# First cross attention: the split of the query weights on ScalarE and VectorE instead of GpSimd

**Trace summary.** The page is one execution under the profiler, slowest core; times in us unless marked ns, Lnnn a source line. Parts: engine busy times, 40 slices in busy tenths (PEclk is TensorE's granted clock), DMA queues, the critical chain, the costliest instruction groups (busy, mean ns, idle before and its releaser), DMA issues. The chain is left out here.

```text
span 1944.0 us, 36892 instructions
## 1 busy us (share of the span) xinstructions
PE 1717.4 (88%) x12429; PEld 1480.3 (76%) x12430; DVE 1275.7 (66%) x3174; ACT 829.1 (43%) x1917; POOL 586.8 (30%) x679
## 2 busy tenths in 40 slices
PE   4999999998999899997799859899797799746998
PEld 3999999998999899995577658789554455446997
DVE  7888888887888778886566446455444588832332
ACT  3555555555555555553344124443232333411232
POOL 4222221222212222123233364455211456321111
PEclk8999999999999999998899959999799899958999
DMA  4121221211121122113000010000641400192110
GB/s 131 39 61 60 61 59 61 55 43 56 58 61 52 47 58 61 56 46 100 0 1 0 0 33 12 22 23 0 192 156 41 176 2 0 22 343 80 52 53 26
DMA packets 86049, 116.54 MB, mean 60 GB/s; under 512 B 10332, under 2 KB 58503, under 8 KB 85769
## 3 DMA queue, kind: packets, MB, share of 16 engines
q1 hardware_dynamic: 82794, 107.49, 18.0%
q0 software_dynamic: 2384, 6.31, 0.9%
q10 hardware_dynamic: 720, 0.79, 0.2%
HBM read 97.48 MB, written 13.28 MB: 57 GB/s over the span
## 5 line engine op out<-in xcount | busy, mean ns | idle before, releaser
L477 ACT CAST x_e_T_hi<-x_e_T_ps 128x384 fp32r<-128x384 f32 x256 | 110.5, 483 | 244.0 <-PE x_e_T_ps L324 244.0
L108 POOL TENSOR_SCALAR x_rstd<-x_mv 128x1 f32<-128x1 f32 (+1 forms) x71 | 15.0, 211 | 623.2 <-DVE x_mv L84 623.1
L336 PE MATMUL x_s_ps<-x_xn_T_hi,x_qk_hi 128*128 128x320 f32 x516 | 173.3, 336 | 18.0 <-DVE x_qk_lo L124 17.7
L485 ACT ACTIVATE x_e<-x_s_ps,x_neg_max 128x320 f32<-128x320 f32 x258 | 135.8, 527 | 119.2 <-DVE x_neg_max L580 115.9
L124 DVE TENSOR_TENSOR x_e_T_lo<-x_e_T_ps,x_e_T_hi 128x384 fp32r<-128x384 f32 x256 | 130.7, 551 | 72.0 <-ACT x_e_T_hi L477 71.1
L336 PE MATMUL x_s_ps<-x_xn_T_hi,x_qk_lo 128*128 128x320 f32 x516 | 161.5, 313 | 0.0
L336 PE MATMUL x_s_ps<-x_xn_T_lo,x_qk_hi 128*128 128x320 f32 x516 | 161.4, 313 | 0.0
L411 PE MATMUL x_u_ps<-x_e_T_hi,x_xn_hi 128*128 128x256 f32 x512 | 151.2, 317 | 0.0
L580 DVE TENSOR_REDUCE x_neg_max<-x_s_ps 128x1 f32<-128x320 f32 x258 | 124.0, 486 | 29.2 <-PE x_s_ps L336 28.7
L586 DVE TENSOR_SCALAR x_p<-x_e,x_share 128x320 f32<-128x320 f32 x258 | 131.7, 510 | 9.1
L411 PE MATMUL x_u_ps<-x_e_T_hi,x_xn_lo 128*128 128x256 f32 x512 | 132.3, 281 | 0.0
(11 more groups left out here) (429 smaller groups left out, 4911.6 us busy)
## 6 DMA issues: line engine op xcount, KB each, us to landing
m_w<-L_ffn_W SPq DMA_DIRECT2D x16, 1024.0 KB, 15.1
x_wq_raw<-w SPq DMA_DIRECT2D x34, 256.0 KB, 3.5
x_raw<-ctx SPq DMA_DIRECT2D x66, 128.0 KB, 2.1
x_wv<-w SPq DMA_DIRECT2D x32, 256.0 KB, 3.0
x_wo<-w SPq DMA_DIRECT2D x32, 256.0 KB, 2.6
x_wk<-w SPq DMA_DIRECT2D x32, 256.0 KB, 3.0
x_keys_T<-ctx_T SPq DMA_DIRECT2D x4, 2048.0 KB, 9.6
x_rows<-ctx SPq DMA_DIRECT2D x4, 2048.0 KB, 15.9
```

What stands on the lines that cost most here:

```text
L108: step.wait(nc.gpsimd.tensor_scalar(rstd[:, 0:n], mv[:, 0:n, 1], EPS, 1.0, ALU.add, ALU.mult))
L336: last = nc.tensor.matmul(s_ps[:, h, 0:ALLK], qk[w_part][:, h, c, m % 2, :], xn_T[k_part][:, g, b, c, :], start=c == at == 0, stop=c == C ...
L477: nc.scalar.copy(e_T[0][:, :, h, :], e_T_ps[:, h, 0:3 * P].rearrange("p (c n) -> p c n", c=3)).then_inc(e_T_hi, 1)
L485: nc.scalar.activation(e[:, h, :], s_ps[:, h, 0:ALLK], ACT.Exp, bias=neg_max[:, h:h + 1], accum_out=total[:, h:h + 1]).then_inc(exp_ready, 1)
```

**Old kernel.**

| | before |
|---|---|
| time, median of 3 runs | 1946.84 us (1946.09 to 1947.7) |
| time of the profiled execution | 1946.09 us |
| span of that execution in the profile | 1944.0 us |
| PE (TensorE matmul) busy | 1717.4 us, 88% |
| DVE (VectorE) busy | 1275.7 us, 66% |
| ACT (ScalarE) busy | 829.1 us, 43% |
| POOL (GpSimd) busy | 586.8 us, 30% |

**Reference program.**

```python
def _L0_xattn_ref(x, latents, ln_m_g, ln_m_b, ln_l_g, ln_l_b, Wq, Wkv, Wout):
    heads, dim_head = (16, 64)
    scale = dim_head ** (-0.5)
    x = layer_norm(x, ln_m_g, ln_m_b)
    lat = layer_norm(latents, ln_l_g, ln_l_b)
    q = lat @ Wq
    kv = jnp.concatenate([x, lat], axis=1) @ Wkv
    k, v = jnp.split(kv, 2, axis=-1)
    q, k, v = (split_heads(q), split_heads(k), split_heads(v))
    dots = jnp.einsum('bhid,bhjd->bhij', q, k) * scale
    attn = jax.nn.softmax(dots, axis=-1)
    out = jnp.einsum('bhij,bhjd->bhid', attn, v)
    return out.transpose(0, 2, 1, 3).reshape(b, m, heads * dim_head) @ Wout
```

**Patch.** ScalarE casts wq_raw into wq hi at the end of its part of each step with m % 4 == 3, and VectorE subtracts for wq lo at the end of its part of the same step. GpSimd no longer splits wq inside the loop; its split ahead of the loop stays. The order of loads, projections and buffers is the same.

```diff
@@ block.scalar, slot(gg, m), odd steps @@
                         nc.scalar.copy(rows(0, at), hat[:, at % 2, :]).then_inc(rows_hi, 1)
+                        if m % 4 == 3:
+                            kk = 2 * j + t // 4 + 2
+                            act.wait_ge(wq_loaded, 16 * (kk + 1))
+                            act.wait_ge(q_mm, kk)
+                            act.wait_ge(wq_ready, kk)
+                            nc.scalar.copy(wq[0][:, :, :], wq_raw[:, :, :]).then_inc(wq_hi_ready, 1)
                         if t == 5:
@@ block.vector, slot(gg, m), odd steps @@
                             remainder(nc.vector, turned_lat(1, jj + 2), lat_ps.rearrange("p (c b n) -> p c b n", c=C, b=2), turned_lat(0, jj + 2)).then_inc(lat_lo, 1)
 
+                        if m % 4 == 3:
+                            dve.wait_ge(wq_hi_ready, 2 * j + t // 4 + 2)
+                            remainder(nc.vector, wq[1][:, :, :], wq_raw[:, :, :], wq[0][:, :, :]).then_inc(wq_ready, 1)
+
@@ block.gpsimd, slot(gg, m), odd steps @@
                             passes(lat_rows_lo, j + 3)
-                        if m % 4 == 1:
-                            split_wq(2 * j + t // 4 + 2)
-
```

**Estimate beforehand.** TensorE was taken as the bound where the change acts. About 15 us saved from its wait for x_qk_lo, less 1.5 us of cost, gave 13.5 us less, 1933.3 us, with a range of 1929 to 1941 us.

**After the run.** New time over old: 0.9902, so faster.

The kernel after takes 1929.36 us (median; 1929.01 to 1929.4 us, with one further execution of 9401.22 us that the comparison leaves out) against 1947.02 us before, 17.7 us less by the medians. The ratio is 0.9902, with a 95% interval of 0.9887 to 0.9917, so it is faster by 16 to 22 us; by the ratio itself it is 19.1 us less, 1927.8 us. In a second session on one chip, with the kernel before beside it, it took 1926.72 us against 1946.62 us, ratio 0.9892 (0.9875 to 0.9908). The forecast was 1933.3 us, 1929 to 1941. The first median lies at the fast end of that range; the time by the ratio and the second session lie past it.

The account below looks back on a forecast made before the run.

Parts of the forecast that it names:

- the 15 us: TensorE's scores waiting for x_qk_lo: 13.6 us in 26 waits, extended to the stage's start, should vanish, saving about 15 us.
- More than the 0.52 us: Each loop split holds VectorE up by 1.09 us, more than TensorE's 0.52 us wait for x_qk_lo, which should vanish.
- The 1.5 us of cost: In every second changed step VectorE also has the latents' remainder; part of its 0.6 us subtraction reaches TensorE, 1.5 us total.
- The strongest way to a slower kernel: VectorE lacks slack in steps with the subtraction: all 32 of 0.65 us reach TensorE, 21 us, about 1953 us.

**Why the prediction was wrong in size.**

**What was forecast.** GpSimd's subtraction for wq lo (the second half of the split of the query weights) holds up x_p, VectorE's scaling of the softmax. So x_qk_lo, VectorE's part of the next product qk, comes late, and TensorE's scores wait for it. Without this about 15 us are saved, 1.5 us are lost to the new subtraction on VectorE, and 1933.3 us remain of 1946.8 us. Measured were 1929.36 us against 1947.02 us, and 1926.72 us against 1946.62 us in a second session.

**The cause was right, and it is shown.** The measured gain comes from one thing: GpSimd's 1.28 us subtraction no longer falls on the VectorE instructions it held up, x_p in all but one of the 32 splits of the loop. In the step read ahead of the prediction x_p took 1.48 us where it takes 0.39 us alone. With a split that nobody reads put back on GpSimd in the new kernel, x_p took up to 1.50 us again and the time was 1949.54 us against 1948.98 us before, ratio 1.0001: nothing of the gain was left. With the whole split kept on GpSimd, but behind the two x_p of a step, the time was 1926.13 us, that of the changed kernel (1926.72 us). So it was not needed that the work left GpSimd, and moving it in time was enough.

The Trainium skill, SBUF — State Buffer, section "Who interferes with whom", says that VectorE in a mode that uses both its ports, which `tensor_scalar` can enter, and GpSimd share a port pair as an exclusive lock, and that the second one blocks until the first is done. By that rule x_p waits for the whole rest of GpSimd's instruction and is not merely slowed. The traces agree as to the end: before, GpSimd's subtraction ended at 420.73 + 1.28 = 422.01 us and x_p at 422.19 us; with the split moved two steps on, where it starts 0.31 us ahead of x_p, they ended at 403.67 and 403.86 us. Every held x_p of 320 columns in the loop of the kernel before ended 0.18 or 0.19 us behind a GpSimd instruction, whether that had begun 0.73 us ahead of x_p or 0.03 us behind it. That x_p ran in a mode with both ports is not recorded, but its speed fits one: from 64 to 320 columns it took 0.14 us more (0.25 and 0.39 us), 0.5 ns a column, where VectorE's subtractions took 0.54 us more from 512 to 1024 columns (0.68 and 1.22 us), 1.1 ns a column. As to who was first the records are less clear: at 420.71 us x_p is recorded 0.02 us ahead of the subtraction that held it.

**The step that failed: the 15 us.** This term was read from the list of TensorE's waits for x_qk_lo, 13.6 us in 26 waits, extended to the start of the stage. What vanished was 22.1 us, the start of the last scores matmul going from 890.2 to 868.1 us. The list undercounts each wait, because it starts the idle time only when the modelled end of the last transposes is past. The matmuls before and after such a wait in the kernel before (start, duration):

```profile
423.99 0.82 PE L324 MATMUL x_e_T_ps<-ident,x_p 128*128 128x128 f32 x6
425.23 0.42 PE L336 MATMUL x_s_ps<-x_xn_T_hi,x_qk_hi 128*128 128x320 f32 x1 [0.42 <-DVE x_qk_lo L124]
```

And the same pair in the kernel after:

```profile
417.83 0.82 PE L324 MATMUL x_e_T_ps<-ident,x_p 128*128 128x128 f32 x6
418.40 0.40 PE L336 MATMUL x_s_ps<-x_xn_T_hi,x_qk_hi 128*128 128x320 f32 x1
```

From start to start it is 1.24 us before and 0.57 us after: 0.67 us was lost, and the list says 0.42. With 0.25 us more for each of 26 waits, 13.6 us become 20.1 us. Measured from start to start over all 128 steps, from the last transpose to the first scores matmul behind it, the kernel before lost 21.0 us in 29 steps more than the kernel after. The rest of the 22.1 us lies mostly at two turns of the unrolled loop, where four steps took 33.3 us before and 31.8 us after, of which about 1.0 us was that wait, and was not traced further.

**"More than the 0.52 us" was the right comparison.** The prediction set the 1.09 us by which x_p was held up against the 0.52 us of the listed wait, and then forecast only the wait. An excess of 1.09 us on VectorE cost TensorE 0.67 us, so some 0.42 us of it was slack. The slack could be read from the rows of the step without a collision: x_qk_lo ended at 410.63 us and the scores began at 411.13 us. The difference of 1.09 and 0.5 us, 0.6 us for each split, comes to 19 us for 32 splits. I had these numbers and took the listed wait for the gain instead.

That sum would have come near the 21.0 us partly by luck, because the 1.09 us do not hold for each split. In the first 32 steps x_p was held up by 0.33 us and by 0.85 to 0.90 us in turn, and the scores came 0 and 0.3 to 0.4 us late. Further on it was 1.04 to 1.09 us, with 0.62 to 0.67 us lost, in one kind of step; in the other, where the cast met VectorE too, VectorE was held up by 1.19 to 1.46 us and 0.8 to 1.0 us were lost.

**The 1.5 us of cost was not there.** The cast took 0.63 us and the subtraction 0.69 us, against estimates of 0.6 and 0.61 to 0.68. The 1.5 us for the steps in which VectorE also has the remainder of the latents were not lost. With the whole change, four steps of the loop took 25.73 and 25.47 us in turn, against 26.3 to 26.6 us in the kernel before from the 33rd step on. With the split kept on GpSimd behind x_p, where VectorE has no new subtraction, they took the same 25.73 and 25.47 us. The strongest way to a slower kernel, that every one of VectorE's subtractions reaches TensorE, would have cost 21 us, and none of it did.

**A give-back that was not forecast.** Behind the stage, the stretch from the last scores to the first feed-forward matmul of the next block took 54.3 us before and 56.9 and 56.6 us in two traces after. In 54 us before, the mean granted clock was 0.75 of 2.4 GHz; in 57 us after it was 0.70. TensorE sat idle for 7.6 us ahead of the next block's first matmul in both, and at the end of that idle time the clock was at 1.2 GHz in both. All four traces whose stage ends near 868 us have the longer stretch and the lower clock, and none of the four others has. That the clock costs these 2 us is inferred from this; what in the earlier start made the time at 1.2 GHz longer was not tested and stays open. The 22.1 us less some 2 us leave about 20 us. The medians differ by 19.9 us in the second session and by 17.7 us in the first, and the ratio of the first stands for 19.1 us.

**What to carry to other kernels.**

When two engines that disturb each other work for the same stage, look for one instruction with several durations in the trace and see what ran on GpSimd beside the long ones. Moving the GpSimd work to a moment where VectorE reads PSUM or waits brought here what moving it to two other engines brought. Size the gain from start-to-start distances in a disturbed and an undisturbed step, and in every kind of step, not from the sum of the listed waits of TensorE: here that gave 13.6 us, and 21.0 us were lost.

**What the runs showed of the hardware.**

The disturbance has a mirror image. In the kernel after, VectorE's new subtraction for wq lo has both inputs in SBUF and ran from 398.15 to 398.84 us. A small GpSimd instruction fell into it:

```profile
398.43 0.47 POOL L108 TENSOR_SCALAR x_rstd<-x_mv 128x1 f32<-128x1 f32 x1 [9.40 <-DVE x_mv L84]
```

It took 0.47 us instead of its median of 0.19 us and ended at 398.90 us, just behind VectorE. This happened in 16 steps, and in 16 others to the instruction behind it. The group's busy time rose from 15.0 to 19.4 us, and the stage ended no later for it (868.1 us, against 868.7 us with the subtraction on GpSimd). The Trainium skill, SBUF — State Buffer, section "Who interferes with whom", states that a VectorE instruction with two SBUF inputs contends with a GpSimd instruction that reads SBUF; the trace agrees, with 0.28 us as the price here.
